# Attention kernel on one core: projection tiles placed in the maxima's PSUM banks, and value products in two half-width parts

## The edit

A step's program order on TensorE becomes: scores 0 and 1, a maximum tile, one part of the values, scores 2 and 3, the other maximum tile, another part of the values. A part is 256 of the 512 columns of all four products of one step; the first part of a step's values is issued behind scores 2 and 3 of the next step, the second part behind scores 0 and 1 of the step after that. The copy of PV to E moves from the end of step 0 to the middle of step 1. Extra tiles no longer take a place in the ring; each one takes one of the two double banks, 1024 columns for the whole batch, between the two maxima of a step, and is issued in four quarters around scores 2 and 3. There are 7 of them per batch instead of 13, at other steps (y at 5 instead of 2 and 3, r at 26 instead of 21 and 24), and two z instead of three in pair 30.

```diff
@@ -60,17 +60,12 @@
 
 
 def _plan():
-    def put(at, kind, g, n):
-        EXTRA[at] = (kind, g, n)
-
     for b in range(B):
         p = PAIRS * (b + 1) + 1
-        for s, kind, n in ((2, "y", 0), (3, "y", 1), (8, "t", 0), (9, "t", 1), (10, "q", 0), (11, "q", 1),
-                           (13, "n", 0), (14, "k", 0), (16, "k", 1), (18, "v", 0), (19, "v", 1),
-                           (21, "r", 0), (24, "r", 1)):
-            put((p + s // TILES, s % TILES), kind, b if kind == "y" else B + b, n)
-    for n, s in enumerate((5, 6, 7)):
-        put((ALL_PAIRS - 2, s), "z", 0, n)
+        for s, kind in ((5, "y"), (12, "t"), (13, "q"), (15, "n"), (17, "k"), (20, "v"), (26, "r")):
+            EXTRA[p + s // TILES, s % TILES] = (kind, b if kind == "y" else B + b, 0)
+    for n, s in enumerate((5, 6)):
+        EXTRA[ALL_PAIRS - 2, s] = ("z", 0, n)
 
 
 _plan()
...
+def units(p, s):
+
+    return [(p + ahead, qt, hh) for ahead, qt in due(p, s) for hh in range(2) if p + ahead < ALL_PAIRS]
+
+
+
+
+HOLDS = [("unit", 0, qt, hh) for qt in range(TILES) for hh in range(2)]
+HOLDS += [("unit", 1, qt, hh) for qt in range(FIRST_AHEAD) for hh in range(2)]
+for _p in range(ALL_PAIRS):
+    for _s in range(TILES):
+        _some = [("unit", *_u) for _u in units(_p, _s)]
+        if (_p, _s) in EXTRA:
+            _some.insert(1, ("extra", _p, _s))
+        HOLDS += _some
+HOLD_AT = {_h: _n for _n, _h in enumerate(HOLDS)}
...
+        def double(*what):
+
+            return MX[:, HOLD_AT[what] % 2, :]
 
...
+            def wait_double(*what):
+
+                if HOLD_AT[what] < 2:
+                    return
+                held = HOLDS[HOLD_AT[what] - 2]
+                if held[0] == "unit":
+                    _, pm, qt, hh = held
+                    pe.wait_ge(mx_taken, 2 * TILES * pm + 2 * qt + hh + 1)
+                    return
+                kind, g, n = EXTRA[held[1:]]
+                if kind == "y":
+                    pe.wait_ge(y_taken, 2 * g + 2)
...
-            def values(p, s):
+            def values(p, s, part):
 
                 step = TILES * p + s
-                if s == 0:
+                if s == 0 and part == 0:
                     if p % PAIRS == 0:
                         pe.wait_ge(v_ready, 2 * (p // PAIRS + 1))
                     wait(pe, evac, p)
                 pe.wait_ge(exp_done, 4 * step + 4)
+                here = slice(part * HALF // 2, (part + 1) * HALF // 2)
                 for j in range(4):
                     half, hh = j // 2, j % 2
                     g = 2 * hh + half
                     v = (hh * TILES + s) * VROW
-                    last = nc.tensor.matmul(PV[32 * g:32 * g + VROW, :], VA[:, p, v:v + VROW],
-                                            PT[:, step % PT_STEPS, j, :], start=(s == 0), stop=(s == TILES - 1))
-                last.then_inc(pv_done, 1)
+
+                    last = nc.tensor.matmul(PV[32 * g:32 * g + VROW, here], VA[:, p, v:v + VROW],
+                                            PT[:, step % PT_STEPS, j, here], start=(s == 0 and part == 0),
+                                            stop=(s == TILES - 1 and part == 1))
+                if part == 1:
+                    last.then_inc(pv_done, 1)
+
+            def values_of_step(p, s, place):
+
+                if place == 0:
+                    if s == 2:
+                        values(p, 0, 0)
+                    elif s > 2:
+                        values(p, s - 2, 1)
+                    elif p > 0:
+                        values(p - 1, TILES + s - 2, 1)
+                elif s == 0:
+                    if p > 0:
+                        values(p - 1, TILES - 1, 0)
+                elif s == 2:
+                    values(p, 0, 1)
+                    values(p, 1, 0)
+                elif s > 2:
+                    values(p, s - 1, 0)
 
             def pair(p):
                 for s in range(TILES):
-
-                    if s > 0:
-                        scores(p, s - 1, 3)
-                    elif p > 0:
-                        scores(p - 1, TILES - 1, 3)
+                    few = units(p, s)
                     scores(p, s, 0)
-                    units = [(p + ahead, qt, hh) for ahead, qt in due(p, s) for hh in range(2)
-                             if p + ahead < ALL_PAIRS]
-                    for unit in units[:1]:
+                    scores(p, s, 1)
+                    for unit in few[:1]:
                         maximum(*unit)
+                    values_of_step(p, s, 0)
                     if s == turn_step(p) and p + 1 < ALL_PAIRS:
                         turn(p + 1)
-                    scores(p, s, 1)
-                    for unit in units[1:]:
+                    if (p, s) in EXTRA:
+                        wait_double("extra", p, s)
+                        extra(p, s, 0)
+                        extra(p, s, 1)
+                    scores(p, s, 2)
+                    scores(p, s, 3)
+                    if (p, s) in EXTRA:
+                        extra(p, s, 2)
+                        extra(p, s, 3)
+                    for unit in few[1:]:
                         maximum(*unit)
-                    scores(p, s, 2)
-                    if s > 0:
-                        values(p, s - 1)
-                    elif p > 0:
-                        values(p - 1, TILES - 1)
-                    if (p, s) in EXTRA:
-                        kind, g, n = EXTRA[p, s]
-                        wait_bank(extra_place(p, s))
-                        tile(kind, g, n, bank(extra_place(p, s))).then_inc(ring_full, 1)
+                    values_of_step(p, s, 1)
+
+            def extra(p, s, quarter):
+
+                kind, g, n = EXTRA[p, s]
+                to = double("extra", p, s)
+                last = None
+                if kind == "y":
+                    if quarter == 0:
+                        pe.wait_ge(on_ready, g + 1)
+                    for k in range(2 * quarter, 2 * quarter + 2):
+                        last = nc.tensor.matmul(to[:, k * 128:(k + 1) * 128], ONN[:, k * 128:(k + 1) * 128],
+                                                w["o1"], start=True, stop=True)
...
+                elif kind in ("q", "k"):
+                    if quarter == 0:
+                        pe.wait_ge(xnt_ready, 2 * g + 2)
+                    here = slice(quarter * HALF // 2, (quarter + 1) * HALF // 2)
+                    last = nc.tensor.matmul(to[:, here], w[f"{kind}2"], XNT[:, here], start=True, stop=True)
...
+                if quarter == 3 and not (kind == "z" and n == 1):
...
-            scores(ALL_PAIRS - 1, TILES - 1, 3)
+            values(ALL_PAIRS - 1, TILES - 2, 1)
 
             pe.wait_ge(mx_taken, 2 * TILES * ALL_PAIRS)
             pe.wait_ge(z_taken, 3)
             for n in range(3):
                 tile("z", 1, n, last_bank[n]).then_inc(z_ready, 1)
                 if n == 0:
-                    values(ALL_PAIRS - 1, TILES - 1)
+                    for part in range(2):
+                        values(ALL_PAIRS - 1, TILES - 1, part)
...
-                        if j == 3 and (p, s) in EXTRA:
-                            kind, g, n = EXTRA[p, s]
-                            if kind in ("t", "q", "k", "n"):
-                                act.wait_ge(ring_full, extra_place(p, s) + 1)
-                                act_extra(kind, g, n, bank(extra_place(p, s)))
                         place = score_at(p, s, j)
                         act.wait_ge(ring_full, place + 1)
                         if j == 0:
                             wait(act, pv_done, step - PT_STEPS + 1)
                         nc.scalar.activation(PT[:, step % PT_STEPS, j, :], bank(place), ACT.Exp).then_inc(exp_done, 1)
-                        if j == 0 and s == turn_step(p) and p + 1 < ALL_PAIRS:
+                        if j == 1 and s == turn_step(p) and p + 1 < ALL_PAIRS:
                             take_turn(p + 1)
-                    if s == 0 and p:
-                        copy_out(p - 1)
+                        if j == 2 and s == 1 and p:
+                            copy_out(p - 1)
+                    if (p, s) in EXTRA and EXTRA[p, s][0] in ("t", "q", "k", "n"):
+                        act_extra(p, s)
                     if later(p, s, -2) in EXTRA:
                         kind, g, n = EXTRA[later(p, s, -2)]
-                        if kind == "z" and n == 2:
+                        if kind == "z" and n == 1:
                             gates(g)
 
...
+            def act_extra(p, s):
+
+                kind, g, _ = EXTRA[p, s]
+                src = double("extra", p, s)
+                act.wait_ge(extra_full, EXTRAS.index((p, s)) + 1)
+                if kind == "t":
+                    nc.scalar.copy(XNT[:, :], src).then_inc(xnt_ready, 2)
+                elif kind == "q":
+                    act.wait_ge(q_third, g)
+                    nc.scalar.activation(QT[:, :], src, ACT.Identity, bias=col["bq2"]).then_inc(q_first, 2)
```

(175 more changed lines are left out.)

44 lines of the change are left out of this document (19 added, 25 removed).

## The program it belongs to

```python
w = jax.nn.softmax(jnp.einsum('bshd,bzhd->bhsz', q, k) / jnp.sqrt(DV), axis=-1)   # layer 1
out = jnp.einsum('bhsz,bzhd->bshd', w, v).reshape(b, s, 128) @ Wo.T + bo
x = x + out
...
q_norm = q / jnp.linalg.norm(q, axis=-1, keepdims=True)                             # layer 2
q_scaled = (q_norm + query_embedding[None]) * jax.nn.softplus(temperature)[None]
attn = jax.nn.softmax(jnp.einsum('bhqd,bhkd->bhqk', q_scaled, k) / math.sqrt(hd), axis=-1)
h = jnp.einsum('bhqk,bhkd->bhqd', attn, v).transpose(0, 2, 1, 3).reshape(Bsz, Nn, C)
...
out = h * masked_gates.sum(axis=-1, keepdims=True)
x = x + out @ Wp.T + bp
```

## Baseline

| what | before |
|---|---|
| time, median of 3 | 767.22 us (765.67 to 767.34) |
| the profiled execution | 769.11 us, span 767.3 us |
| TensorE (PE) busy | 690.5 us, 90% |
| VectorE (DVE) busy | 669.0 us, 87% |
| ScalarE (ACT) busy | 585.8 us, 76% |
| GpSimd (POOL) busy | 149.6 us, 20% |
| mean granted TensorE clock | 0.961 |

### Its profile

One profiled execution on the slowest core, in us unless ns is written; L12 is line 12 of the kernel. 1 busy time (PEld: TensorE's weight loads), 2 busy tenths in 40 slices (PEclk: granted clock), 3 DMA queues, 4 the chain that ended last, 5 costly groups with the idle time before them and its releaser, 6 DMA issues.

```text
span 767.3 us, 12003 instructions
## 1 busy us (share of the span) xinstructions
PE 690.5 (90%) x4400; PEld 170.5 (22%) x4400; DVE 669.0 (87%) x796; ACT 585.8 (76%) x1156; POOL 149.6 (20%) x122
## 2 busy tenths in 40 slices
PE   4579999999999789999999798999999999999883
PEld 1221112222221222222222222222222222222212
DVE  2888999999999776899999696899999999999476
ACT  4456878888888576788888577778888888888780
POOL 3455000000001146472000131936000110000000
PEclk9676999999999999999999899999999999999997
DMA  3525111111113011033112210115111311110020
GB/s 101 176 83 205 46 47 47 46 46 47 46 46 90 20 47 41 21 114 127 47 47 77 76 44 13 37 47 205 52 47 46 99 53 43 46 41 15 5 80 28
DMA packets 29067, 48.74 MB, mean 64 GB/s; under 512 B 5972, under 2 KB 10100, under 8 KB 29008
## 3 DMA queue, kind: packets, MB, share of 16 engines
q1 hardware_dynamic: 25088, 34.92, 14.6%
q0 software_dynamic: 3920, 13.04, 4.9%
HBM read 31.38 MB, written 16.11 MB: 62 GB/s over the span
## 4 chain that ended last, share of the span: by engine, by line
PE 69%; DVE 15%; ACT 6%; issue 6%; DMA 2%; SPq 1%; POOL 1%; ACTq 0%; DVEq 0%; POOLq 0%
PE PV L487 28%; PE RG L471 23%; PE MX L422 11%; DVE NM L748 9%; ACT PT L626 3%; ACT E L649 2%; PE RG L531 2%; DMA KD<-k_parts 1%; PE RG L528 1%; DVE stats L831 1%; PE MX L531 1%; PE RG L536 1%; SPq L342 1%; DVE VA L805 1%; SPq L332 1%
## 5 line engine op out<-in xcount | busy, mean ns | idle before, releaser
L748 DVE TENSOR_REDUCE NM<-MX 128x1 f32<-128x1024 f32 x512 | 599.2, 1218 | 44.0 <-PE MX L422 42.6
L626 ACT ACTIVATE PT<-RG 128x512 f32<-128x512 f32 x1024 | 536.8, 602 | 116.0 <-PE RG L471 115.2
L471 PE MATMUL RG<-QD,KD 50*128 50x512 bf16 x1024 | 297.0, 389 | 23.3 <-ACT PT L626 11.9
L487 PE MATMUL PV<-PT,VA 128*9 128x512 f32 x2048 | 271.1, 601 | 2.7
L422 PE MATMUL MX<-KD,QD 48*128 48x512 bf16 x992 | 209.3, 387 | 9.6 <-DVE NM L748 9.1
L471 PEld LDWEIGHTS RG<-QD,KD 50*128 50x128 bf16 x1024 | 72.8, 93 | 356.4 <-ACT PT L626 277.5
L422 PEld LDWEIGHTS MX<-KD,QD 48*128 48x128 bf16 x992 | 50.3, 95 | 71.1 <-DVE NM L748 67.9
L1078 POOL DMA_DIRECT2D ON<-head_sums x6 | 3.3, 550 | 289.3 <-DMA head_sums<-E 162.8
L1027 POOL TENSOR_TENSOR RN<-N,half_neg 128x64 f32<-128x64 f32 x4 | 42.2, 10561 | 32.1 <-ACT N L671 32.1
L487 PEld LDWEIGHTS PV<-PT,VA 128*9 128x9 f32 x2048 | 30.5, 88 | 67.5 <-issue 50.2
L649 ACT COPY E<-PV 128x512 f32<-128x512 f32 x32 | 18.6, 581 | 1.3 <-PE PV L487 1.3
(11 more groups left out here) (129 smaller groups left out, 275.0 us busy)
## 6 DMA issues: line engine op xcount, KB each, us to landing
QD<-q_parts SPq DMA_DIRECT2D x128, 96.0 KB
KD<-k_parts SPq DMA_DIRECT2D x128, 96.0 KB
q_parts<-QB POOLq DMA_DIRECT2D x9, 256.0 KB, 2.9
q_parts<-QB POOLq DMA_DIRECT2D x3, 768.0 KB, 4.6
k_parts<-KB POOLq DMA_DIRECT2D x9, 256.0 KB, 5.0
k_parts<-KB POOLq DMA_DIRECT2D x3, 768.0 KB, 7.7
head_sums<-E SPq DMA_DIRECT2D x124, 18.0 KB
QD<-NB SPq DMA_DIRECT2D x128, 2.0 KB
```

The lines of the kernel that those rows point to most:

```text
L471: nc.tensor.matmul(bank(place), KD[rows, i, hh, s * 128:(s + 1) * 128], QD[rows, i, hh, half * HALF:(half + 1) * HALF], start=True, stop=T ...
L487: last = nc.tensor.matmul(PV[32 * g:32 * g + VROW, :], VA[:, p, v:v + VROW], PT[:, step % PT_STEPS, j, :], start=(s == 0), stop=(s == TILE ...
L626: nc.scalar.activation(PT[:, step % PT_STEPS, j, :], bank(place), ACT.Exp).then_inc(exp_done, 1)
L748: nc.vector.tensor_reduce(NM[:, pm % 2, c:c + 1], MX[:, hh, :], AX.X, ALU.max, negate=True)\
```

## Timing with the edit

Run time went down by 4.1%.

| what | before | after |
|---|---|---|
| time, median | 767.28 us (765.67 to 767.53) | 735.15 us (733.29 to 736.95) |
| ratio | | 0.9585, 95% interval 0.9552 to 0.9619 |
| span of the profiled execution | 767.3 us | 731.9 us |
| TensorE, VectorE, ScalarE busy | 690.5, 669.0, 585.8 us | 669.0, 658.5, 602.5 us |

What follows compares the result with a forecast made beforehand. The prediction took VectorE to bound the plain pairs, the loop of TensorE and ScalarE close behind. Gains of 6 + 2 + 7 + 8 = 23 us gave 744 us, with 730 to 764 us in 8 of 10 cases.

Steps and rivals of the forecast that it cites:

- the undivided values starve ScalarE, and that splitting ends it: Loop of TensorE and ScalarE: 1.05 us of undivided values leave a 0.31 us hole per 2.37 us step; splitting should end starvation.
- VectorE bounded the plain pairs before, with the loop of TensorE and ScalarE close behind: Plain pairs before: VectorE busy 19.40 of 20 us, ScalarE 17.41; the loop's step takes 2.37 us.
- VectorE then is the only bound of plain pairs: Plain pairs after the split: ScalarE should no longer starve, leaving VectorE as the only bound.
- The term of 6 us for plain pairs: Plain pairs, some 380 us: about 0.3 of VectorE's 0.6 idle us in 20 comes back, 6 us.
- 15 us for the tiles, 7 of them for the output projection's wait on GpSimd: Tile stretches: 7 us from the output projection three steps later, 8 us from whole tiles in quarters outside the ring.
- a gain of 8 us, whole tiles outside the ring: Tile stretches: whole tiles in quarters outside the ring let exponentials run on, 4 us per batch, 8 us.
- this hold: Tile stretches: a tile read by ScalarE holds a maximum bank, so only 4 us more was taken from each batch.
- 2 us at the end: Pairs 30 and 31: the 0.31 us hole closes in part, but PV's later copy delays the last head's sums; 2 us.
- The way to the other side, half-width products that cost more than half: TensorE's values: two parts taking 1.5 us instead of 1.05 lengthen 256 steps by 0.2 us, giving 803 us; slower 0.10.
- the sum of 23 us: Whole kernel: gains of 6 us plain pairs, 2 us last pairs, 7 us output projection and 8 us tiles.

## Review

### Why the prediction was right on the direction and the range, and wrong on the terms

The forecast was 744 us, from 767, and 735.15 us was measured, inside the range of 730 to 764 us. The main cause is the division of the value products into two half-width parts: put alone into the kernel before, with its later places and the later copy of PV, it took the time from 765.5 to 742.6 us, about 23 of the 32 us. With all else of the change kept and only this undone, the kernel took 795.5 us.

- **That the undivided values starve ScalarE, and that splitting ends it: right.** Before, a step without maxima took 2.37 us for 2.06 us of exponentials. Afterwards fifteen exponentials ran in 7.47 us without a pause. The kernel before with whole values at a later place and the later copy of PV took 796.4 us, so it is neither the place nor the copy, but the two separate blocks. With the whole block of 0.97 us in between, 1.72 us passed before from one score to ScalarE's start on the next, and the exponentials left in the ring of three score banks lasted only 1.42 us, which leaves the hole of 0.30 us; with half a block it is 1.51 us, and pauses of 0.3 us after every fourth exponential are gone.
- **That VectorE bounded the plain pairs before, with the loop of TensorE and ScalarE close behind: the other way round.** The loop takes 2.37 us a step with maxima and without. Eight of them are 18.96 of the pair's 19.61 us, and ScalarE's timeline has the other 0.65 us too, 0.49 where it copies the maxima and 0.16 at the copy of PV. VectorE does the same pair in 18.69 us once it is fed. So the loop was the bound, and VectorE waited on it.
- **That VectorE then is the only bound of plain pairs: right.** It ran sixteen reductions in 18.36 us of an 18.69 us pair. TensorE is not far behind: sixteen half steps of 1.09 us are 17.4 us.
- **The term of 6 us for plain pairs: mis-sized, 17.9 us measured in 20 pairs, 0.9 us each.** The step that failed was to take VectorE's 0.6 us of idle in 20 as the most to be won, and to count half of it. The busy time itself held waiting: a reduction in an unbroken run costs 1.148 us, in the broken runs of before 1.18 us and more. Busy time of the reductions fell by 11.2 us with their number unchanged.
- **15 us for the tiles, 7 of them for the output projection's wait on GpSimd: the sum is too large, and its two parts came out the other way.** Moving the tiles is worth about 8 us beyond the new order alone (743.0 us with it, 735.2 us with the tiles moved as well). The later step of the output projection alone is worth about 13 us: with it back at the early step TensorE stood for 11.0 us in both batches together, ran the 7 us after the first wait at a granted clock of 0.57, and the kernel took 748.0 us. What was counted as a gain of 8 us, whole tiles outside the ring, did not show as one: with the early step the kernel with tiles in the double banks was slower than the one with tiles in the ring, 748.0 against 743.0 us; the two differ in the tiles' steps too, so which step takes the 5 us stays open. Tiles moved without the split and the new score order even cost 18 us (784.0 us), where the trace shows VectorE idle for 3.3 us twice in one pair, because a tile that waits for ScalarE holds one of only two maximum banks. The forecast named this hold and sized it too low.
- **2 us at the end: 3.5 us measured** from the copy of pair 29 to the end. Each of the last two distances between copies is 2.6 us shorter, and behind the last copy 1.8 us go back; there VectorE's reciprocals wait 4.9 us for the transfer of head sums, which before were in time.
- **The way to the other side, half-width products that cost more than half: did not come to matter.** Two parts in a row took 0.98 us and one undivided block 0.97 us. A part by itself took 0.55 us, so two that stand apart take 1.10 us: a little more than the whole, far from the 1.5 us of the forecast, and TensorE did not become the bound.

The errors went opposite ways, +12 us on the plain pairs and about -7 us on the tiles, and the start, which had no term, gave 2.4 us. That the sum of 23 us came within 9 us of the 32 is in part luck.

### What to carry to other kernels

In an in-order queue, compare the time from one feed of a ring to the reader's start on the next with the work that the ring still holds: if it is longer, split the longest block in between and put the parts between the feeds; moving it whole can make things worse. Busy time of the bounding engine isn't its floor when its operands come just in time: take the floor from an unbroken run of the same instruction. And before work is moved into a scarcer buffer, ask who frees that buffer, and when.

### What the runs showed of the hardware

Reductions of 1024 float32 columns from PSUM start 1.14 us apart in a long run ((18.36 - 1.22) / 15; 1.13 us in twelve of them with the split alone put into the kernel before, (13.66 - 1.22) / 11), although one alone is shown with 1.22 us. The Trainium skill, Vector Engine (DVE) Microarchitecture Reference, section "Measured stream behaviour on trn2", gives 1.0417 ns per column and about 75 ns per instruction after queue overlap; an estimate from that page is 1.142 us for 1024 columns. The trace agrees within 1%, though the page measured integer streams.

Halving four float32 products that write 9 partitions each to four places of a bank doubled their number to 4096. Eight half-width instructions by themselves hold TensorE for 0.55 us, sixteen in a row for 0.98 us, eight full-width ones for 0.97 us. The products' own busy time rose from 271.1 to 312.6 us. TensorE's busy total still fell from 690.5 to 669.0 us, as that of the scores, which now stand in overlapping pairs, fell from 297.0 to 231.9 us, although it issues half as many instructions more (6464 instead of 4400). The Trainium skill, Perfetto Trace Analysis, section "Identifying the Most-Contended Engine", warns that the busy share of matmuls is no measure of how near TensorE is to its limit; here the trace agrees, as the share stood at 90% before and 91% after while the time fell by 4%.
